# Squares of h summed by accumulating DMAs instead of GpSimd's adds, in the first FFN block of a cross-attention and FFN kernel

## The chip, the cores and the metric

The kernel runs on one core of a Trainium2 chip. The metric is the device time of one execution in microseconds. The kernel before takes 501.43 us (median of 3 runs, 501.38 to 501.5).

## The reference

`x` and `ctx_2048` are 16 batches of 128 x 512 float32. Two layers are added to x, the second on the result of the first:

```
x = x + attention(layernorm(x), ctx, ctx)     # scores: sigmoid(Q^T K / sqrt(128)), contracted over the 128 rows
gate, up = split(layernorm(x) @ quant(w_gate_up).T)
h  = silu(gate) * up                          # 2048 columns
hn = h * rsqrt(mean(h*h) + eps)               # rms norm over the 2048 columns
x = x + hn @ quant(w_proj).T
```

`quant` makes weights ternary: in groups of 64 values, a scale (the mean magnitude) and each value rounded to -1, 0 or 1 times it, in bf16. The change concerns mean(h*h).

## The kernel before, in words

The program is written for the five engines by hand: each engine has its own list of instructions, and semaphores with counted values (`wait_ge`, `then_inc`) order them. There is no planner.

The first stage takes the 16 batches one after another: layer norm, the attention's matmuls, and beside them the rounding and transposing of w_gate_up, one step of 256 rows per batch. Then come four FFN blocks of four token tiles (512 tokens) each. A block works in 16 chunks of 128 columns of h (`HC` = 16, written as `NJ` = 4 passes of `PER_J` = 4 chunks). For each chunk c, with p = c mod 2 naming one of two buffers:

- TensorE makes gate and up in `pair[p]` (L803).
- ScalarE writes silu(gate) to `silu[p]` (L402). VectorE multiplies it with up into `h[p]` (L652).
- A high part of h (`h_hi`) and the remainder (`h_lo`) are written: in block 0 by ScalarE (L416) and GpSimd (L287), in later blocks both by VectorE.
- ScalarE writes the square of h back into `silu[p]` (L417), and GpSimd adds it into `sq_acc` (L292), which it has set to zero before the block (L275). ScalarE's silu of chunk c waits, by `acc_ready`, for the add of chunk c-2, which reads the same buffer.

After the chunks TensorE multiplies h with w_proj, token tile by token tile (u = 0 to 3, L822). After u = 0 it sums the squares over the partitions with a column of ones (L831, one matmul for each of the four tiles); VectorE and GpSimd make `inv_rms` of it, and VectorE adds the scaled product to x (L695).

Block 0 also rounds w_proj. In VectorE's list an even chunk has, after h: `q_mask` (L499), `q_hat` (L504), `q_minus` (L508), `group_scales` of the next step (L479), `q_plus` (L512), `round_scales` (L485); an odd chunk has, after h, `q_sign` (L516) and `magnitudes` (L490). The last step has its sign in the even chunk. ScalarE spreads the scales in the even chunks (`half_b` L334 and `scale_b` L336), and copies the transposed weights out (`wp_out` L436). TensorE transposes them after the even chunks (L729), the last set inside u = 0. GpSimd issues the loads of w_proj (`load_wp`, L224) in odd chunks, when `q_sign` has let go of the buffer. These loads turn float32 in HBM into bf16 in SBUF. SyncE's queue carries x, ctx, the stores and the DMA transposes, nothing of this change.

`normed[1]`, a buffer of 128 x 512 float32, serves the attention stage and is idle in the FFN blocks.

Of the kernel before, what the change touches and what calls it, by code (L numbers as in the profile page):

```python
# [10 lines left out]
ALU = mybir.AluOpType  # L11
# [3 lines left out]
P = 128  # L15
# [15 lines left out]
def alone(engine, semaphore, value, made, count):  # L31


    engine.wait_ge(made, count)
    wait(engine, semaphore, value)
# [9 lines left out]
def xattn_ffn(nc, x, ctx, w_gate_up, w_proj, out):  # L45
# [3 lines left out]
    HC = H // P  # L49
# [8 lines left out]
    PER_J = 4  # L58
    NJ = HC // PER_J
# [5 lines left out]
    with ExitStack() as stack:  # L65
# [6 lines left out]
        def sem(name):  # L72
            return stack.enter_context(nc.semaphore(name))
# [5 lines left out]
        normed = [sb(f"normed{i}", [P, D], F32) for i in range(2)]  # L79
# [11 lines left out]
        ones = sb("ones", [P, 1], F32)  # L91
# [22 lines left out]
        with ExitStack() as phase2:  # L114
# [3 lines left out]
            silu = [sb(f"silu{i}", [P, TOK], F32, phase2) for i in range(2)]  # L118
            h = [sb(f"h{i}", [P, TOK], F32, phase2) for i in range(2)]
            sq_acc = sb("sq_acc", [P, TOK], F32, phase2)  # L120
# [4 lines left out]
        w_bank = psum("w_bank", [P, 2 * D], BF16)  # L125
        x_bank = psum("x_bank", [P, 2 * D], F16)
        attn_out, vt_bank = acc
        ss_bank = w_bank[:, 0:2 * TPB].bitcast(F32)


# [11 lines left out]
        wt_done, wt_ready = sem("wt_done"), sem("wt_ready")  # L142
        s_stats2, var2_ready, rstd2_ready, x2_ready = sem("s_stats2"), sem("var2_ready"), sem("rstd2_ready"), sem("x2_ready")
        x2_turned = sem("x2_turned")
        x2h_ready, x2l_ready, xt_done, xt_ready = sem("x2h_ready"), sem("x2l_ready"), sem("xt_done"), sem("xt_ready")
        gate_done, up_done, silu_ready, h_ready = sem("gate_done"), sem("up_done"), sem("silu_ready"), sem("h_ready")
        hh_ready, hl_ready, sq_ready, acc_ready = sem("hh_ready"), sem("hl_ready"), sem("sq_ready"), sem("acc_ready")
# [3 lines left out]
        ZEROED = 2  # L151
# [60 lines left out]
        @block.gpsimd  # L212
        def _(pool):
            def load_w(n, p):

                wait(pool, w_quant, n - 1)
                src = wg_rows[n] if isinstance(n, int) else wg_rows[bass.ds(n, 1)].rearrange("a p t d -> (a p) t d")
                pool.dma_start(w_in[p][:, :].rearrange("p (t d) -> p t d", t=2), src).then_inc(wt_in[p], 16)

            def load_wp(j, f):  # L220

                wait(pool, w_quant, j * 2 + (GU_STEPS + f - 1))
                src = wp_rows[f, j] if isinstance(j, int) else wp_rows[f, bass.ds(j, 1)].rearrange("a p c -> (a p) c")
                pool.dma_start(w_in[f][:, :], src).then_inc(wt_in[f], 16)  # L224

            def rstd_of(b, p):
                pool.wait_ge(var_ready, b + 1)
                nc.gpsimd.tensor_tensor(rstd[p][:, :], var_eps[p][:, :], neg_half[:, 0:1], ALU.pow).then_inc(rstd_ready, 1)  # L228

            def rstd2_of(t):  # L230
                pool.wait_ge(var2_ready, t + 1)
                nc.gpsimd.tensor_tensor(rstd2[:, :], var_eps2[:, :], neg_half[:, 0:1], ALU.pow).then_inc(rstd2_ready, 1)

            def x2_low(t, rows, parts):
                pool.wait_ge(x2h_ready, t + 1)
                nc.gpsimd.tensor_tensor(parts[:, 1, :], rows[:, :], parts[:, 0, :],
                                        ALU.subtract).then_inc(x2l_ready, 1)

            load_w(0, 0)
            load_w(1, 1)  # L240
            nc.gpsimd.memset(ident[:, :], 0.0).then_inc(ident_made, 1)
            pool.wait_ge(ident_made, 1)
            nc.gpsimd.affine_select(out=ident[:, :], in_=ident[:, :], compare_op=ALU.not_equal, fill=1.0, base=0,
                                    pattern=[[-1, P]], channel_multiplier=1).then_inc(ident_made, 1)
            pool.wait_ge(consts_made, 2)
            rstd_of(0, 0)
            rstd_of(1, 1)

            def slot(b, p):
                if ln2_slot(b - 1):  # L250
                    t = b - 1 - LN2_AT
                    x2_low(t, x2_early[t % 2], x2_parts_early[t % 2])
                if not isinstance(b, int) or b + 2 <= LAST:
                    rstd_of(b + 2, p)
                if ln2_slot(b):
                    rstd2_of(b - LN2_AT)
                if isinstance(b, int) and b == LAST:
                    load_wp(0, 0)
                elif not isinstance(b, int) or b >= 1:
                    load_w(b + 1, 1 - p)  # L260

            for b in range(4):
                slot(b, b % 2)
            with pool.Fori(2, LOOPED // 2) as i:
                slot(i * 2, 0)
                slot(i * 2 + 1, 1)
            for b in range(LOOPED, B):
                slot(b, b % 2)

            def ffn_block(b):  # L270
                first = isinstance(b, int) and b == 0
                last = isinstance(b, int) and b == BLOCKS - 1

                alone(pool, ss_done, b, consts_made, 2)
                nc.gpsimd.memset(sq_acc[:, :], 0.0).then_inc(acc_ready, ZEROED)  # L275
                if first:
                    load_wp(0, 1)

                def chunks(j, more=False):

                    for cc in range(PER_J):
                        g = b * HC + j * PER_J + cc
                        if more and cc in (1, 3):
                            load_wp(j + 1, cc // 2)
                        if first:
                            pool.wait_ge(hh_ready, g + 1)
                            nc.gpsimd.tensor_tensor(row(h_lo, j * PER_J + cc), h[cc % 2][:, :],  # L287
                                                    row(h_hi, j * PER_J + cc).bitcast(F32),
                                                    ALU.subtract).then_inc(hl_ready, 1)
                        pool.wait_ge(sq_ready, g + 1)  # L290
                        pool.wait_ge(acc_ready, g + (b + 1) * ZEROED)
                        nc.gpsimd.tensor_tensor(sq_acc[:, :], sq_acc[:, :], silu[cc % 2][:, :], ALU.add).then_inc(acc_ready, 1)  # L292
                        if cc == 0 and not first and not last:
                            rstd2_of((b + 1) * TPB + j)
                        if cc == 1 and not first and not last:
                            x2_low((b + 1) * TPB + j, normed[0], x2_parts)

                if first:
                    with pool.Fori(0, NJ - 1) as j:
                        chunks(j, True)  # L300
                    chunks(NJ - 1)
                    rstd2_of(TPB)
                    x2_low(TPB, normed[0], x2_parts)
                    rstd2_of(TPB + 1)
                else:
                    with pool.Fori(0, NJ) as j:
                        chunks(j)
                pool.wait_ge(ms_ready, b + 1)
                nc.gpsimd.tensor_tensor(inv_rms[:, :], mean_sq[:, :], neg_half[:, :], ALU.pow).then_inc(inv_ready, 1)
                if first:  # L310
                    for t in range(TPB + 1, 2 * TPB):
                        if t > TPB + 1:
                            rstd2_of(t)
                        x2_low(t, normed[0], x2_parts)

            ffn_block(0)
            with pool.Fori(1, BLOCKS - 1) as b:
                ffn_block(b)
            ffn_block(BLOCKS - 1)
# [3 lines left out]
        def _(act):  # L323
# [66 lines left out]
            def ffn_block(b):  # L390
                first = isinstance(b, int) and b == 0
                last = isinstance(b, int) and b == BLOCKS - 1

                def chunks(j, end=False):

                    for cc in range(PER_J):
# [1 line left out]
                        p = cc % 2  # L398
                        act.wait_ge(gate_done, g + 1)

                        act.wait_ge(acc_ready, g + (b * ZEROED + 1))
                        nc.scalar.activation(silu[p][:, :], pair[p][:, 0, :], ACT.Silu,  # L402
                                             scale=1.0 / X_SCALE).then_inc(silu_ready, 1)
                        if first and cc in (0, 2):
# [15 lines left out]

                if first:
                    chunks(0)
                    with act.Fori(1, NJ - 1) as j:
                        chunks(j)
                    chunks(NJ - 1, end=True)
                    for u in range(TPB):
                        x2_high(TPB + u, normed[0], x2_parts)
                else:
                    with act.Fori(0, NJ) as j:
                        chunks(j)  # L430
# [276 lines left out]
        def _(pe):  # L707
# [76 lines left out]
            def ffn_block(b, at):  # L784
# [27 lines left out]
                for u in range(TPB):  # L812
# [12 lines left out]
                    last.then_inc(proj_done, 1)  # L825
                    if u == 0:

                        pe.wait_ge(acc_ready, (b + 1) * (HC + ZEROED))
                        wait(pe, ms_ready, b)
                        for v in range(TPB):  # L830
                            ss = nc.tensor.matmul(ss_bank[:, v:v + 1], sq_acc[:, v * P:(v + 1) * P], ones[:, :],  # L831
                                                  start=True, stop=True)
                        ss.then_inc(ss_done, 1)


# [23 lines left out]
```

## Time and profile before

| | before |
|---|---|
| median of 3 runs | 501.43 us |
| profiled execution | 501.44 us |
| its span | 499.7 us |
| TensorE busy | 481.2 us (96%) |
| VectorE busy | 313.8 us (63%) |
| ScalarE busy | 208.9 us (42%) |
| GpSimd busy | 194.3 us (39%) |

The span is the time from the first to the last instruction of the profiled execution. Busy shares are means over stages with different limits; the stretch that counts here is the first FFN block. In the profile PE is TensorE's matmuls, DVE is VectorE, ACT is ScalarE, POOL is GpSimd. The time of a DMA "to landing" runs from the start of the instruction that issues it until its semaphore has its full count.

### The profile page before, as it was taken

How to read it: one execution, taken by the hardware profiler on the slowest of the kernel's cores; microseconds unless marked ns; L12 is line 12 of the kernel's file. 1: busy time of each engine (PE TensorE's matmuls, PEld its weight loads, DVE VectorE, ACT ScalarE, POOL GpSimd, SP SyncE). 2: the span in 40 equal slices, each digit the busy share in tenths (PEclk: the TensorE clock that was granted, in tenths of full speed). 3: DMA queues.
4: the chain of work that ended last, by engine and by line, in shares of the span. 5: the costliest groups of instructions: out<-in, count | busy, mean ns of one | idle time of the engine just before them, and what ended most of it. 6: DMA issues, size and time to landing. Idle time of an engine off the chain costs nothing.

```text
span 499.7 us, 7316 instructions
## 1 busy us (share of the span) xinstructions
PE 481.2 (96%) x2122; PEld 268.3 (54%) x2122; DVE 313.8 (63%) x521; ACT 208.9 (42%) x288; POOL 194.3 (39%) x166
## 2 busy tenths in 40 slices
PE   8999999999998788799999999999999999999997
PEld 3445444455443333488544458844446874444785
DVE  4999988899689988932577761057775114545311
ACT  3777667676875576421234330024332003333100
POOL 2222212244057576652266561045565103454300
PEclk9999999999998999899999999999999999999999
DMA  7344454432121121014111110101111100000011
GB/s 181 107 92 105 91 118 106 84 86 42 22 44 22 21 33 30 0 21 108 40 21 21 21 22 21 43 21 21 21 21 21 42 21 22 0 0 0 1 42 42
DMA packets 25103, 22.21 MB, mean 44 GB/s; under 512 B 13824, under 2 KB 17920, under 8 KB 25088
## 3 DMA queue, kind: packets, MB, share of 16 engines
q1 hardware_dynamic: 19584, 15.73, 11.1%
q0 software_dynamic: 5504, 6.29, 8.7%
q8 instruction: 8, 0.13, 0.1%
q14 instruction: 7, 0.06, 0.0%
HBM read 20.97 MB, written 4.19 MB: 50 GB/s over the span
## 4 chain that ended last, share of the span: by engine, by line
PE 79%; DVE 7%; issue 7%; ACT 3%; DMA 2%; POOL 1%; DVEq 0%; ACTq 0%; SPq 0%; POOLq 0%
PE pair L803 33%; PE acc L822 23%; PE acc L737 10%; PE pair L721 10%; DVE w_q L499 3%; ACT half_b L334 1%; DMA X<-x 1%; PE w_bank L729 1%; PE acc L712 1%; DVE w_q L504 1%; DVE h L652 1%; DMA w_in<-w_proj 1%; ACT silu L417 1%; PE w_bank L831 1%; DVE w_q L512 1%
## 5 line engine op out<-in xcount | busy, mean ns | idle before, releaser
L803 PE MATMUL pair<-x2T,WT 128*128 128x512 f16 (+1 forms) x1024 | 226.2, 383 | 0.0
L803 PEld LDWEIGHTS pair<-x2T,WT 128*128 x1024 | 100.5, 99 | 121.1 <-issue 5.0
L292 POOL TENSOR_TENSOR sq_acc<-sq_acc,silu 128x512 f32<-128x512 f32 x64 | 99.2, 1551 | 125.9 <-ACT silu L417 125.9
L822 PE MATMUL acc<-WpT,h_hi 128*128 128x512 f32 x256 | 100.9, 394 | 0.0
L822 PE MATMUL acc<-WpT,h_lo 128*128 128x512 f32 x256 | 99.7, 390 | 0.0
L652 DVE TENSOR_TENSOR h<-silu,pair 128x512 f32<-128x512 f32 x64 | 43.9, 686 | 49.8 <-PE pair L803 44.1
L417 ACT ACTIVATE silu<-h 128x512 f32<-128x512 f32 x64 | 40.2, 628 | 82.3 <-DVE h L652 82.3
L402 ACT ACTIVATE silu<-pair 128x512 f32<-128x512 f32 x64 | 37.9, 591 | 85.0 <-PE pair L803 85.0
L737 PE MATMUL acc<-scores,VT 128*128 128x512 f32 x128 | 58.4, 599 | 0.4 <-DVE X L473 0.4
L721 PE MATMUL pair<-C,normed 128*128 128x512 f32 x128 | 57.7, 593 | 0.2 <-DVE normed L468 0.2
L695 DVE SCALAR_TENSOR_TENSOR X<-acc,inv_rms,X 128x512 f32<-128x512 f32 (+1 forms) x16 | 12.0, 751 | 69.4 <-PE acc L822 64.4
L822 PEld LDWEIGHTS acc<-WpT,h_hi 128*128 128x128 f32 x256 | 48.1, 188 | 10.3
L822 PEld LDWEIGHTS acc<-WpT,h_lo 128*128 128x128 f32 x256 | 48.1, 188 | 9.9
L662 DVE TENSOR_TENSOR h_lo<-h,h_hi 128x512 f32 x48 | 49.6, 1033 | 4.9
L228 POOL TENSOR_TENSOR rstd<-var_eps,neg_half 128x1 f32<-128x1 f32 x16 | 14.1, 883 | 68.9 <-DVE var_eps L462 68.9
L372 ACT ACTIVATE scores<-pair 128x1024 f32<-128x1024 f32 x32 | 32.3, 1023 | 16.3 <-PE pair L721 16.3
L737 PEld LDWEIGHTS acc<-scores,VT 128*128 128x128 f32 x128 | 23.1, 190 | 24.0 <-issue 24.0
L721 PEld LDWEIGHTS pair<-C,normed 128*128 128x128 f32 x128 | 23.1, 190 | 23.6 <-issue 23.0
L334 ACT ACTIVATE half_b<-w_scale 128x1024 bf16<-128x1024 bf16 x24 | 25.3, 1052 | 12.9 <-DVE w_scale L485 12.9
L479 DVE TENSOR_REDUCE w_sum<-w_in 128x16 f32<-128x1024 bf16 x24 | 28.8, 1199 | 2.4 <-DMA w_in<-w_proj 1.9
L287 POOL TENSOR_TENSOR h_lo<-h,h_hi 128x512 f32 (+1 forms) x16 | 23.1, 1442 | 14.1 <-ACT h_hi L416 14.0
L729 PE MATMUL w_bank<-identb,w_q 128*128 128x128 bf16 x192 | 14.9, 221 | 13.0 <-DVE w_q L516 13.0
(58 smaller groups left out, 393.4 us busy)
## 6 DMA issues: line engine op xcount, KB each, us to landing
X<-x SPq DMA_DIRECT2D x16, 256.0 KB, 2.9
C<-ctx SPq DMA_DIRECT2D x16, 256.0 KB, 2.7
w_in<-w_gate_up POOLq DMA_DIRECT2D x16, 256.0 KB, 3.9
out<-X SPq DMA_DIRECT2D x16, 256.0 KB, 2.0
w_in<-w_proj POOLq DMA_DIRECT2D x8, 256.0 KB, 4.0
x2T<-x_parts SPq DMA_TRANSPOSE x12, 3.0
```

The costliest lines, as they stand in the source:

```text
L292: nc.gpsimd.tensor_tensor(sq_acc[:, :], sq_acc[:, :], silu[cc % 2][:, :], ALU.add).then_inc(acc_ready, 1)
L334: nc.scalar.activation(half_b[:, :].rearrange("p (g e) -> p g e", e=GROUP), s, ACT.Copy, scale=0.5).then_inc(wb_ready, 1)
L372: nc.scalar.activation(scores[p][:, 2 * i:2 * i + 2, :], pair[i][:, :, :], ACT.Sigmoid, scale=float(S) ** -0.5).then_inc(sig_ready, 1)
L402: nc.scalar.activation(silu[p][:, :], pair[p][:, 0, :], ACT.Silu, scale=1.0 / X_SCALE).then_inc(silu_ready, 1)
L417: nc.scalar.activation(silu[p][:, :], h[p][:, :], ACT.Square).then_inc(sq_ready, 1)
L479: nc.vector.tensor_reduce(w_sum[:, :], w_in[p][:, :].rearrange("p (g e) -> p g e", e=GROUP), AX.X, ALU.add, apply_absolute_value=True).the ...
L652: nc.vector.tensor_tensor(h[p][:, :], silu[p][:, :], pair[p][:, 1, :], ALU.mult).then_inc(h_ready, 1)
L662: nc.vector.tensor_tensor(row(h_lo, c), h[p][:, :], row(h_hi, c).bitcast(F32), ALU.subtract).then_inc(hl_ready, 1)
L721: last = nc.tensor.matmul(pair[i][:, r, :], normed[p][:, n], C[p][:, :], start=True, stop=True)
L737: last = nc.tensor.matmul(attn_out[:, :], VT[p][:, n * P:(n + 1) * P], scores[p][:, n, :], start=(n == 0), stop=(n == KD - 1))
L803: last = nc.tensor.matmul(pair[p][:, side, :], w[:, k * P:(k + 1) * P], rows, start=(k == 0 and part == 0), stop=(k == KD - 1 and part == 1))
L822: last = nc.tensor.matmul(acc[u % 2][:, :], rows[:, c, u * P:(u + 1) * P], WpT[:, c, :], start=(c == 0 and part == 0), stop=(c == HC - 1 a ...
```

## The change

In block 0 GpSimd issues, for each chunk, a DMA from `silu[p]` to one of two sums: `sq_acc` for even chunks, `normed[1]` for odd ones. The DMAs of chunks 0 and 1 copy, the others add (`accum_op`). Each sum has a semaphore: a DMA waits for the one before it on the same sum, the silu of chunk c waits for the DMA of chunk c-2, and TensorE waits for both sums before L831's successor, where two matmuls per tile, one for each sum, accumulate. The memset of `sq_acc` is left out in block 0. GpSimd's and ScalarE's loops over the chunks of block 0 are written out. Blocks 1 to 3 do as before, with counts moved.

```
+        sq_sums = [sq_acc, normed[1]]
+        sq_summed = [sem(f"sq_summed{i}") for i in range(2)]
...
+            def square_sum(c):
+                if c < 2:
+                    pool.dma_start(sq_sums[c % 2][:, :], silu[c % 2][:, :]).then_inc(sq_summed[c % 2], 16)
+                else:
+                    pool.wait_ge(sq_summed[c % 2], 16 * (c // 2))
+                    pool.dma_start(sq_sums[c % 2][:, :], silu[c % 2][:, :], accum_op=ALU.add).then_inc(sq_summed[c % 2], 16)
...
-                alone(pool, ss_done, b, consts_made, 2)
-                nc.gpsimd.memset(sq_acc[:, :], 0.0).then_inc(acc_ready, ZEROED)
                 if first:
                     load_wp(0, 1)
+                else:
+                    alone(pool, ss_done, b, consts_made, 2)
+                    nc.gpsimd.memset(sq_acc[:, :], 0.0).then_inc(acc_ready, ZEROED)
...
                         pool.wait_ge(sq_ready, g + 1)
-                        pool.wait_ge(acc_ready, g + (b + 1) * ZEROED)
+                        if first:
+                            square_sum(j * PER_J + cc)
+                            continue
+                        pool.wait_ge(acc_ready, g + b * ZEROED - HC)
                         nc.gpsimd.tensor_tensor(sq_acc[:, :], sq_acc[:, :], silu[cc % 2][:, :], ALU.add).then_inc(acc_ready, 1)
...
-                    with pool.Fori(0, NJ - 1) as j:
+                    for j in range(NJ - 1):
                         chunks(j, True)
...
-                        act.wait_ge(acc_ready, g + (b * ZEROED + 1))
+                        if not first:
+                            act.wait_ge(acc_ready, g + b * ZEROED - (HC + 1))
+                        elif j * PER_J + cc >= 2:
+                            act.wait_ge(sq_summed[p], 16 * ((j * PER_J + cc) // 2))
...
-                    with act.Fori(1, NJ - 1) as j:
+                    for j in range(1, NJ - 1):
...
-                        pe.wait_ge(acc_ready, (b + 1) * (HC + ZEROED))
+                        sums = sq_sums if first else [sq_acc]
+                        if first:
+                            pe.wait_ge(sq_summed[0], 16 * (HC // 2))
+                            pe.wait_ge(sq_summed[1], 16 * (HC // 2))
+                        else:
+                            pe.wait_ge(acc_ready, b * (HC + ZEROED))
                         wait(pe, ms_ready, b)
                         for v in range(TPB):
-                            ss = nc.tensor.matmul(ss_bank[:, v:v + 1], sq_acc[:, v * P:(v + 1) * P], ones[:, :],
-                                                  start=True, stop=True)
+                            for i, part in enumerate(sums):
+                                ss = nc.tensor.matmul(ss_bank[:, v:v + 1], part[:, v * P:(v + 1) * P], ones[:, :],
+                                                      start=(i == 0), stop=(i == len(sums) - 1))
```

## Rows read from the trace of the kernel before

**Rows 1.** The page's chain that ended last: shares of the span by engine.

```profile
PE 79%; DVE 7%; issue 7%; ACT 3%; DMA 2%; POOL 1%; DVEq 0%; ACTq 0%; SPq 0%; POOLq 0%
```

**Rows 2.** First block by window: us, engines' busy us (instructions), PE clock, DMA share, GB/s.

```profile
132.00:212.00 80.00, 66.98 (x342) 31.25 (x341) 70.10 (x85) 49.95 (x74) 47.26 (x37) 0.96 0.18 27
```

**Rows 3.** VectorE's timeline: start us, us, engine line op out<-in, idle before.

```profile
142.66 1.28 DVE L512 TENSOR_TENSOR w_q<-w_q,w_abs 128x1024 bf16<-128x1024 bf16 x1
...
153.65 0.68 DVE L652 TENSOR_TENSOR h<-silu,pair 128x512 f32<-128x512 f32 x1
...
157.06 2.17 DVE L499 TENSOR_TENSOR w_q<-w_abs,half_b 128x1024 bf16<-128x1024 bf16 x1 [0.34 <-ACT half_b L334]
159.26 0.69 DVE L504 TENSOR_TENSOR w_q<-w_q,scale_b 128x1024 bf16<-128x1024 bf16 x1
159.99 1.64 DVE L508 TENSOR_TENSOR w_q<-w_q,w_abs 128x1024 bf16<-128x1024 bf16 x1
...
163.36 0.68 DVE L652 TENSOR_TENSOR h<-silu,pair 128x512 f32<-128x512 f32 x1
```

**Rows 4.** GpSimd's timeline in the same period.

```profile
155.57 0.57 POOL L224 DMA_DIRECT2D w_in<-w_proj  x1 [2.53 <-ACT h_hi L416]
156.17 1.28 POOL L287 TENSOR_TENSOR h_lo<-h,h_hi 128x512 f32 x1
157.40 1.27 POOL L292 TENSOR_TENSOR sq_acc<-sq_acc,silu 128x512 f32<-128x512 f32 x1
159.51 1.57 POOL L287 TENSOR_TENSOR h_lo<-h,h_hi 128x512 f32 x1 [0.84 <-ACT h_hi L416]
```

**Rows 5.** Timeline of all engines ahead of the block's first chunk: VectorE and GpSimd.

```profile
130.79 0.59 POOL L224 DMA_DIRECT2D w_in<-w_proj  x1 [6.67 <-DVE w_q L516]
...
131.10 0.69 DVE L499 TENSOR_TENSOR w_q<-w_abs,half_b 128x1024 bf16<-128x1024 bf16 x1
...
131.92 0.69 DVE L504 TENSOR_TENSOR w_q<-w_q,scale_b 128x1024 bf16<-128x1024 bf16 x1
...
132.65 0.69 DVE L508 TENSOR_TENSOR w_q<-w_q,w_abs 128x1024 bf16<-128x1024 bf16 x1
```

**Rows 6.** ScalarE's timeline: silu of chunks 2, 4 and 14, and an h_hi.

```profile
145.71 0.58 ACT L402 ACTIVATE silu<-pair 128x512 f32<-128x512 f32 x1
...
155.42 0.58 ACT L402 ACTIVATE silu<-pair 128x512 f32<-128x512 f32 x1
...
158.69 0.62 ACT L416 ACTIVATE h_hi<-h 128x512 f32 x1
...
204.03 0.58 ACT L402 ACTIVATE silu<-pair 128x512 f32<-128x512 f32 x1
```

**Rows 7.** The page's DMA lines: bytes of HBM; issues xcount, KB each, us to landing.

```profile
HBM read 20.97 MB, written 4.19 MB: 50 GB/s over the span
...
X<-x SPq DMA_DIRECT2D x16, 256.0 KB, 2.9
C<-ctx SPq DMA_DIRECT2D x16, 256.0 KB, 2.7
...
out<-X SPq DMA_DIRECT2D x16, 256.0 KB, 2.0
w_in<-w_proj POOLq DMA_DIRECT2D x8, 256.0 KB, 4.0
```

**Rows 8.** The chain in order of time, from the block's end on: start us, us, what.

```profile
210.13 1.68 DVE w_q L516
211.86 0.62 PE w_bank L729 x8
...
218.00 0.79 PE w_bank L831 x8
...
240.72 55.27 PE pair L803 x256
```

**Rows 9.** GpSimd's timeline: the add of the block's last chunk.

```profile
215.39 1.29 POOL L292 TENSOR_TENSOR sq_acc<-sq_acc,silu 128x512 f32<-128x512 f32 x1
```

More of the change, by code:

```diff
@@ L290, in chunks @@
                         pool.wait_ge(sq_ready, g + 1)
-                        pool.wait_ge(acc_ready, g + (b + 1) * ZEROED)
+                        if first:
+                            square_sum(j * PER_J + cc)
+                            continue
+                        pool.wait_ge(acc_ready, g + b * ZEROED - HC)
                         nc.gpsimd.tensor_tensor(sq_acc[:, :], sq_acc[:, :], silu[cc % 2][:, :], ALU.add).then_inc(acc_ready, 1)
-                        if cc == 0 and not first and not last:
+                        if cc == 0 and not last:
                             rstd2_of((b + 1) * TPB + j)
-                        if cc == 1 and not first and not last:
+                        if cc == 1 and not last:
                             x2_low((b + 1) * TPB + j, normed[0], x2_parts)
                 if first:
-                    with pool.Fori(0, NJ - 1) as j:
+                    for j in range(NJ - 1):
                         chunks(j, True)
```

## The prediction

> **What bounds the kernel now.** I read the chain of waits first, then the busy times by stretch, then the instructions of each engine in order of time. The chain is TensorE for 79% of the span [rows 1], and most of what is not TensorE lies in one place, the first FFN block, about 132 to 212 us. There VectorE is busy 70.10 of 80 us and TensorE 66.98 [rows 2]: this block does in VectorE, beside h, the ternary rounding of w_proj, and it is the stretch in which a faster VectorE shortens the end. From 212 us on TensorE runs through, so time saved or lost before 212 us reaches the end whole.
>
> The block repeats every two chunks. From one odd h (L652) at 153.65 to the next at 163.36 are 9.71 us [rows 3], and from the silu of chunk 2 at 145.71 to that of chunk 14 at 204.03 are six such periods of 9.72 us [rows 6]. In a period the chain goes from the odd h through ScalarE (h_hi, the square, the next even silu, half_b) to the mask L499 3.41 us later, then 6.30 us in VectorE (mask, hat, minus, group sums, plus, scales) to the next odd h [rows 3]. Two of these VectorE instructions are stretched. The mask takes 2.17 us and minus 1.64 us, where the same instructions took 0.69 each at 131.10 and 132.65, with GpSimd reading no tensor [rows 3, 5]. Both have two operands in SBUF, and both end about 0.55 us after a GpSimd instruction: the mask at 159.23 behind the add, which ended at 158.67, and minus at 161.63 behind the h_lo subtraction, which ended at 161.08 [rows 3, 4]. So each waits until GpSimd is through. The mask's wait is the add's doing (with h_lo ahead of it), and minus's is h_lo's, which stays.
>
> **What the change removes.** Sixteen adds of some 1.3 us (1.27 at 157.40 [rows 4]) leave GpSimd in this block; the 48 of the other blocks stay. What that is worth is the stretch on the path. From mask to hat it was 2.20 us against 0.82 undisturbed: 1.38 us a period [rows 3, 5]. Minus is freed by the shift: with the mask short, minus is over 2.27 us after the mask's start (0.82, 0.73 and 0.72 [rows 5]), while the even h_lo, set by ScalarE, starts 2.45 us after it (159.51 against 157.06) [rows 3, 4]. That takes off 0.95 more. Plus may then wait for h_lo in its place, 0.6 at most, as at 142.66 (1.28 us for 0.69) [rows 3]. By this alone the period falls to 3.41 + 6.30 - 1.38 - 0.95 = 7.4, or 8.0 with the new wait. TensorE puts in a floor next to it: 55.27 / 16 = 3.45 us a chunk, twice, and one set of transposes at 0.62 makes 7.5 [rows 8].
>
> **What it adds: a DMA in the loop.** The silu of chunk c writes the buffer that holds the square of chunk c-2, so ScalarE now waits until that chunk's DMA has landed. In program order: the even silu starts at S; its h_hi starts at S + 3.27 and the h_lo behind it at S + 4.09 (155.42, 158.69, 159.51) [rows 4, 6]; h_lo, undisturbed, holds GpSimd for 1.23 (156.17 to 157.40) [rows 4]; then GpSimd issues the DMA at S + 5.32. It lands L later, and ScalarE starts the next even silu about 0.06 after (an estimate for the wake-up). The period can't be shorter than 5.38 + L. Behind the waiting silu stand half_b, scale_b, the copy of WpT and h_hi on ScalarE, and for half_b waits the mask: the whole loop. The odd chunk has more room: its h_lo starts 2.52 us after the odd h and its DMA is issued 3.75 after it (156.17 and 157.40 against 153.65) [rows 3, 4]; with the silu ahead of h (about 0.65) that loop is 4.4 + L, so a landing 1 us later behind the w_proj load on the same queue costs nothing. GpSimd's new waits for the previous sum of the same parity are over by then, since the silu between needed it; behind them the load and h_lo are not held. The w_proj load, issued 1.92 us after the odd h (155.57), lands 4.0 us later [rows 4, 7], still about 1 us ahead of its group sums in the new period.
>
> **L, the unknown price.** No accumulating DMA is in the trace. Bounds: a store of 256 KB from SBUF lands in 2.0 us, issued by SP; the w_proj load, issued by GpSimd like the sums and in as many rows of 2 KB, in 4.0 [rows 7]. That load converts: the kernel reads 20.97 MB from HBM, 8.39 of them x and ctx, so 24 loads of 256 KB written read 12.58 MB, twice what they write [rows 7]. An accumulating DMA also reads two bytes for each one written, the square and the old sum. So the load is the nearest row, with HBM as its source. What HBM costs: X<-x takes 2.9 and out<-X 2.0 for equal bytes [rows 7], 0.9 at most. That gives 3.1 to 4.0; I take L = 3.6. Upwards it is open: an adder that halves the rate of the load could reach 8.0 (twice 4.0); downwards the store's 2.0.
>
> The Trainium skill, "DMA: Bandwidth & Descriptors" (Anatomy of one DMA), gives about 2.0 us plus the bytes over 436 GB/s for a DMA issued by GpSimd: 2.6 us for 256 KB as an estimate from that page, and the time would be that of the first rival below. The trace does not follow it on the nearest transfer, which takes 4.0 us [rows 7] where the page's formula, with 512 KB read, gives 3.2.
>
> **The sum.** With L = 3.6 the period is 8.98: six periods save 6 x 0.74 = 4.4. The stretch from chunk 0 to chunk 2 ends with plain copies and loses the stretched plus at 142.66: 0.6 [rows 3]. At the block's end, transposes wait for the last sign: 211.86 - 204.03 = 7.83 after the silu of chunk 14 [rows 6, 8]. Now the mask is undisturbed, plus is over at S + 4.6 ahead of h_lo, h_lo ends at about 5.8 and sign 0.55 behind it, with no add between (sign took 1.68 because of it [rows 8]): 6.4, a gain of 1.4. Against that, chunk 15's DMA is issued where the add started, 3.53 after the transposes' start (215.39 - 211.86), and TensorE wants the sum 6.14 after it (218.00) [rows 8, 9]. It lands at 3.53 + L, the wake-up 0.06 behind, so TensorE stands L - 2.55 = 1.05 us, with u = 1 to 3 behind it. The sum of squares takes two matmuls where it took one: 0.79 once more [rows 8]. The memset that leaves (before the block) and the loops written out hide behind waits of GpSimd for sign and h_hi; without that cover they would be worth a few tenths. So 4.4 + 0.6 + 1.4 - 1.05 - 0.8 = 4.6, and in general 29.8 - 7 L. From the profiled execution's 501.44 (span 499.7 and 1.7 around it) this makes 496.8; the median of the runs, 501.43, is the same.
>
> **Rivals.**
> - The DMA is quick, L up to 2.6: the loop is bound by VectorE and TensorE again, period 7.5 to 8.0. At 2.6: 29.8 - 18.2 = 11.6, so 489.8. For it: the store's 2.0. Against: what the load takes over a store on the same bytes written.
> - The DMA takes the place of what it removed, L from 4.1 to 4.4: 500.3 to 502.4, no change. For it: the load's own 4.0 with a little for the adding.
> - Slower: the accumulation is slow. From L = 4.26 on, the wait of the even silu and TensorE's wait at the sum of squares cost more than the stretched mask did. At L = 5.0 the period is 10.4 and the time 506.6; at 8.0 it is 13.4 and 527.6. For it: no row shows the adder's rate. Against: reading two for one is what the load does at 4.0.
> - The change doesn't free the mask, because h_lo alone (or scale_b, which reads beside it) keeps it stretched: the period stays near 9.7, the end gains nothing, and the stall and the matmuls cost 1.9: 503.3. Against: the mask ends 0.56 after the add, not after h_lo [rows 3, 4].
>
> **Chances.** L between 2.9 and 4.1, my case: 0.50. Quick DMA: 0.12. No change: 0.12. Slow accumulation: 0.23. Mask not freed: 0.03. A change under 0.2% (1 us) can't be told from none here. Faster 0.62, same 0.12, slower 0.26. My case alone runs from 491.9 (L = 2.9: 9.5 less) to 500.3. The range for 8 in 10 takes in half of the quick case and the nearer half of the slow one: 490.5 to 507.
>
> **What would show it.** L402 waiting for the sum's DMA in the even chunks from 4 to 14; the DMA's landing near 3.6; odd h to odd h about 9.0; mask near 0.8; TensorE idle about 1 us before the first block's sum of squares, which then counts 16 instructions where L831 has 8. If masks stay near 2.2, the cause I give is wrong; if the period is 5.4 + L with another L, only the size is.

## The result, and the profile after

The changed kernel takes 495.68 us (median, 494.7 to 497.06) against 501.47 us of the kernel before: ratio 0.9887, 95% interval 0.9859 to 0.9914. The profiled execution took 495.0 us, 6.44 less than that of before. The four executions lie in two pairs, 494.7 and 495.0 us at a mean granted TensorE clock of 1.000 and 496.36 and 497.06 us at 0.997, and the median falls between them.

The page's chain by engine, which answers to [rows 1], and the first block's window, which answers to [rows 2] (columns as there):

```profile
PE 82%; issue 6%; DMA 4%; POOL 4%; DVE 3%; ACT 1%; DVEq 0%; POOLq 0%; ACTq 0%
```

```profile
132.00:212.00 80.00, 71.43 (x386) 36.40 (x384) 58.10 (x93) 53.83 (x78) 39.84 (x42) 1.00 0.45 79
```

VectorE's work in the window has gone from 70.10 to 58.10 us, and in the chain DMA and GpSimd have risen to 4% each, from 2% and 1%, and VectorE has fallen from 7% to 3%. Who ends the waits now is seen on ScalarE, in the silu of chunks 2, 4, 6, 8 and 14, which answer to [rows 6] (the last bracket is the idle time ahead, and what ended it):

```profile
145.64 0.58 ACT L418 ACTIVATE silu<-pair 128x512 f32<-128x512 f32 x1
...
154.57 0.60 ACT L418 ACTIVATE silu<-pair 128x512 f32<-128x512 f32 x1 [1.28 <-DMA sq_acc<-silu]
...
163.11 0.60 ACT L418 ACTIVATE silu<-pair 128x512 f32<-128x512 f32 x1 [0.86 <-DMA sq_acc<-silu]
...
171.63 0.60 ACT L418 ACTIVATE silu<-pair 128x512 f32<-128x512 f32 x1 [0.85 <-DMA sq_acc<-silu]
...
197.11 0.60 ACT L418 ACTIVATE silu<-pair 128x512 f32<-128x512 f32 x1 [0.84 <-DMA sq_acc<-silu]
```

From chunk 4 on each even silu waits for the DMA of the sum. From chunk 2 to chunk 14 are 51.47 us, 8.58 a period where it was 9.72; the first of the six periods takes 8.93, the other five 8.51 on average. VectorE in one of these periods, odd h to odd h, answers to [rows 3]:

```profile
168.93 0.67 DVE L668 TENSOR_TENSOR h<-silu,pair 128x512 f32<-128x512 f32 x1
...
173.30 0.69 DVE L515 TENSOR_TENSOR w_q<-w_abs,half_b 128x1024 bf16<-128x1024 bf16 x1 [0.35 <-ACT half_b L347]
174.25 0.69 DVE L520 TENSOR_TENSOR w_q<-w_q,scale_b 128x1024 bf16<-128x1024 bf16 x1 [0.26 <-ACT scale_b L349]
174.97 0.69 DVE L524 TENSOR_TENSOR w_q<-w_q,w_abs 128x1024 bf16<-128x1024 bf16 x1
...
176.71 0.74 DVE L528 TENSOR_TENSOR w_q<-w_q,w_abs 128x1024 bf16<-128x1024 bf16 x1
...
177.45 0.68 DVE L668 TENSOR_TENSOR h<-silu,pair 128x512 f32<-128x512 f32 x1
```

Mask and minus are at 0.69 us, from 2.17 and 1.64, and plus at 0.74. GpSimd in the same period answers to [rows 4]; L277 is the issue of an accumulating DMA:

```profile
170.51 0.56 POOL L226 DMA_DIRECT2D w_in<-w_proj  x1 [1.32 <-DVE w_q L532]
171.07 1.29 POOL L297 TENSOR_TENSOR h_lo<-h,h_hi 128x512 fp32r<-128x512 f32 x1
172.29 0.91 POOL L277 DMA_DIRECT2D normed<-silu  x1
175.64 1.26 POOL L297 TENSOR_TENSOR h_lo<-h,h_hi 128x512 fp32r<-128x512 f32 x1 [2.44 <-ACT h_hi L432]
176.86 0.87 POOL L277 DMA_DIRECT2D sq_acc<-silu  x1
```

The page's DMA lines, with [rows 7] (xcount, KB each, us to landing):

```profile
w_in<-w_proj POOLq DMA_DIRECT2D x8, 256.0 KB, 4.0
sq_acc<-silu POOLq DMA_DIRECT2D x8, 256.0 KB, 3.2
normed<-silu POOLq DMA_DIRECT2D x8, 256.0 KB, 3.7
```

The block's end, in the chain in order of time and on TensorE, answers to [rows 8 and 9]:

```profile
203.52 0.62 PE L745 MATMUL w_bank<-identb,w_q 128*128 128x128 bf16 x8 [0.85 <-DVE w_q L532]
```

```profile
207.05 3.25 DMA normed<-silu
210.30 0.14 issue
210.44 1.92 PE w_bank L853 x16
...
234.26 55.27 PE pair L819 x256
```

The last DMA is issued 3.53 us after the transposes' start, where the add had been, and TensorE begins the sum of squares 6.92 us after it, where it was 6.14. These lines make up the gain: six periods 58.32 - 51.47 = 6.85; all up to the silu of chunk 2 (145.71 and 145.64), 0.07; from the silu of chunk 14 to the transposes 7.83 - 6.41 = 1.42; TensorE's wait - 0.78; sixteen matmul instructions for eight - 1.13. Together 6.43, for 6.44 measured. TensorE's granted clock is no part of it, though it differs: before, it is 0.52 and 0.63 in 156 to 158 and 158 to 160 us and 0.50 and 0.68 in 204 to 206 and 206 to 208, so for most of these at the lower of its two levels (1.2 GHz), and in the changed kernel it is 1.00 through the block. The period with the first drop takes 9.71 us, like the mean of the six, and the stretch with the second takes 7.83, where the run with the loops alone (below), at a clock of 1.00, takes 209.77 - 201.95 = 7.82.

### The profile page after: what moved, and what is told of

Read it like the earlier page. It is cut to its first block, busy times and chain, and to the rows that moved or that the text cites. A ratio compares the mean times of both kernels' runs of the same rounds, so it can differ in the third digit from the quotient of the medians.

```text
span 493.3 us, 7252 instructions
## 1 busy us (share of the span) xinstructions
PE 479.4 (97%) x2130; PEld 268.5 (54%) x2130; DVE 295.3 (60%) x521; ACT 210.0 (43%) x288; POOL 181.8 (37%) x165
## 4 chain that ended last, share of the span: by engine, by line
PE 82%; issue 6%; DMA 4%; POOL 4%; DVE 3%; ACT 1%; DVEq 0%; POOLq 0%; ACTq 0%
PE pair L819 34%; PE acc L838 22%; PE pair L737 11%; PE acc L753 11%; POOL h_lo L297 2%; DMA w_in<-w_proj 2%; PE acc L728 2%; DMA sq_acc<-silu 1%; PE w_bank L745 1%; PE acc L780 1%; PE w_bank L853 1%; DVE w_q L532 1%; POOL normed L277 1%; DMA normed<-silu 1%; DVE h L668 1%
## 5 line engine op out<-in xcount | busy, mean ns | idle before, releaser
L819 PE MATMUL pair<-x2T,WT 128*128 128x512 f16 (+1 forms) x1024 | 223.0, 379 | 0.0
L305 POOL TENSOR_TENSOR sq_acc<-sq_acc,silu 128x512 f32<-128x512 f32 x48 | 77.3, 1610 | 128.1 <-ACT silu L433 128.1
L678 DVE TENSOR_TENSOR h_lo<-h,h_hi 128x512 f32 x48 | 46.2, 963 | 4.9
L297 POOL TENSOR_TENSOR h_lo<-h,h_hi 128x512 fp32r<-128x512 f32 x16 | 21.1, 1316 | 22.8 <-ACT h_hi L432 22.7
L349 ACT ACTIVATE scale_b<-w_scale 128x1024 bf16<-128x1024 bf16 x24 | 25.1, 1044 | 0.0
```

The costliest lines, as they stand in the source:

```text
L678: nc.vector.tensor_tensor(row(h_lo, c), h[p][:, :], row(h_hi, c).bitcast(F32), ALU.subtract).then_inc(hl_ready, 1)
L819: last = nc.tensor.matmul(pair[p][:, side, :], w[:, k * P:(k + 1) * P], rows, start=(k == 0 and part == 0), stop=(k == KD - 1 and part == 1))
```

## The experiments

Theory A is the prediction's: GpSimd's adds hold up VectorE's instructions with two operands in SBUF, the DMAs take that away, and a landing of L makes the period 5.38 + L. B, C, D and E are rivals, named in the expectations. Ratios are to the kernel before on the same chip, with their 95% interval in brackets behind them.

**The loops alone.**

```
-                    with pool.Fori(0, NJ - 1) as j:
+                    for j in range(NJ - 1):
...
-                    with act.Fori(1, NJ - 1) as j:
+                    for j in range(1, NJ - 1):
```

> The kernel before with only GpSimd's and ScalarE's loops over block 0's chunks written out; the adds stay. Theory A (the adds hold up VectorE's two-operand instructions; the DMAs remove that): writing out only moves the w_proj load and the odd h_lo and add behind it some 0.35 us earlier (1.57 us after the odd h in the changed kernel against 1.92 before), so the mask still ends 0.55 us behind the add, about 0.35 us earlier in each of six periods: 2 us, 499.4, mask about 1.8 us. Theory B (the gain comes from the written-out loops, not from the missing adds): most of the 6.4 us, 495 to 496.

Measured: 500.18 us (498.9 to 500.82), ratio 0.9965 (0.9948 to 0.9981). The period is (201.95 - 145.70) / 6 = 9.38, 0.34 under before. One odd chunk on GpSimd, and the mask beside it on VectorE:

```profile
173.60 0.57 POOL L224 DMA_DIRECT2D w_in<-w_proj  x1 [2.19 <-DVE w_q L516]
174.19 1.29 POOL L287 TENSOR_TENSOR h_lo<-h,h_hi 128x512 fp32r<-128x512 f32 x1
175.42 1.28 POOL L292 TENSOR_TENSOR sq_acc<-sq_acc,silu 128x512 f32<-128x512 f32 x1
```

```profile
175.43 1.82 DVE L499 TENSOR_TENSOR w_q<-w_abs,half_b 128x1024 bf16<-128x1024 bf16 x1 [0.34 <-ACT half_b L334]
```

The add ends at 176.70 and the mask at 177.25, 0.55 behind it, as before the change. So the stretch follows the add when the add moves, and B falls: the loops are worth 1.4 us of the medians (2.1 in the profiled executions), not the gain. The prediction had put these at nothing. Between this run and the changed kernel only the sums differ: 500.18 - 495.68 = 4.5 us is what the DMAs are worth once the loops are written out.

**No sums at all.** The memset of `sq_acc` comes back so that TensorE has something to read.

```
                         if first:
-                            square_sum(j * PER_J + cc)
                             continue
...
-                        elif j * PER_J + cc >= 2:
-                            act.wait_ge(sq_summed[p], 16 * ((j * PER_J + cc) // 2))
```

> The changed kernel without any summing of squares in block 0: no DMAs, no adds, none of their waits; the eight matmuls over the sums stay (on a buffer of zeros and one with old contents). It shows what the block does without adds and without the DMA's latency. Theory A (after the change the period is 5.38 plus the landing, 8.5): the period falls to TensorE's and VectorE's 7.5 to 8.0, TensorE's stall of 0.8 goes: 6 x 0.7 + 0.8 = about 5 us under the changed kernel's 495.0, 490. Theory C (VectorE and ScalarE set the period of 8.5 themselves, the DMA's wait is only the last to end): 494.2, the stall alone.

Measured: 487.75 us (487.45 to 488.2), ratio 0.9715 (0.9683 to 0.9747). The silu of chunks 8 and 10:

```profile
167.97 0.58 ACT L416 ACTIVATE silu<-pair 128x512 f32<-128x512 f32 x1
...
175.54 0.58 ACT L416 ACTIVATE silu<-pair 128x512 f32<-128x512 f32 x1
```

The period is 7.57. The block's other work needs no more, so in the changed kernel the DMAs, not VectorE or ScalarE, make it 8.58: C falls here. The time came out 2 us below the 490 named, mostly since the period lies at the lower end of the 7.5 to 8.0.

**Four buffers.** DMAs and all their traffic stay; only the wait moves back by two chunks.

```
+        silu4 = [silu[0][:, :], silu[1][:, :], x2T[:, 6, :].bitcast(F32), x2T[:, 7, :].bitcast(F32)]
...
-                        elif j * PER_J + cc >= 2:
-                            act.wait_ge(sq_summed[p], 16 * ((j * PER_J + cc) // 2))
+                        elif j * PER_J + cc >= 4:
+                            act.wait_ge(sq_summed[p], 16 * ((j * PER_J + cc) // 2 - 1))
```

> The changed kernel with four buffers for the squares in block 0 in place of two (the third and fourth in slots of x2T that are idle then): the silu of chunk c waits for the DMA of chunk c-4. All DMAs stay. Theory A: no silu waits for a DMA, the period falls to 7.5 to 8.0, TensorE's stall at the end stays: about 4 us under the changed kernel's 495.0, 491. Theory C, or that the DMAs' traffic itself slows the loop: 495.

Measured: 489.6 us (488.63 to 492.52), ratio 0.9759 (0.971 to 0.9808). The silu of chunks 4, 8 and 12, and TensorE at the sum of squares (chunks 2, 6, 10 and 14 write the new buffers, by edits that are left out here):

```profile
152.63 0.58 ACT L420 ACTIVATE silu<-pair 128x512 f32<-128x512 f32 x1
...
167.76 0.58 ACT L420 ACTIVATE silu<-pair 128x512 f32<-128x512 f32 x1
...
183.04 0.58 ACT L420 ACTIVATE silu<-pair 128x512 f32<-128x512 f32 x1
```

```profile
203.93 0.35 PE L855 MATMUL w_bank<-ones,sq_acc 128*128 128x1 f32 x2 [0.78 <-DMA normed<-x2T]
```

The period is 30.41 / 4 = 7.60 with every DMA still there, as long as without them. It was the wait for the landing, and not traffic, that held the changed kernel at 8.58; the stall at the end, 0.78, stays as A has it.

**Memsets for adds.** GpSimd is kept busy but reads nothing.

```
-                        nc.gpsimd.tensor_tensor(sq_acc[:, :], sq_acc[:, :], silu[cc % 2][:, :], ALU.add).then_inc(acc_ready, 1)
+                        if first:
+                            nc.gpsimd.memset(x2T[:, 5:8, :].bitcast(F32), 0.0).then_inc(acc_ready, 1)
+                        else:
+                            nc.gpsimd.tensor_tensor(sq_acc[:, :], sq_acc[:, :], silu[cc % 2][:, :], ALU.add).then_inc(acc_ready, 1)
```

> The kernel before with its loops written out (as e1_unrolled), each of block 0's adds replaced by a memset of 1536 elements on an idle buffer: GpSimd is held for about as long (some 1.4 us) but reads nothing; the sum of squares of block 0 is left out. Theory A (it is GpSimd's reading that holds VectorE's second operand): the mask is held by h_lo at most, about 0.7 to 1.0 us, minus is over ahead of h_lo, the period is 7.5 to 8.0 and the time 488 to 491. Rival D (GpSimd's being busy, or its writing, is what holds VectorE): masks stay near 1.8 to 2.2 and the time near that of e1_unrolled, 499.

Measured: 488.05 us (487.32 to 488.22), ratio 0.9715 (0.9683 to 0.9748); the period is (192.00 - 145.73) / 6 = 7.71. Two memsets on GpSimd, and VectorE beside them:

```profile
166.32 1.39 POOL L293 MEMSET x2T<- 128x1536 f32 x1
...
170.32 1.39 POOL L293 MEMSET x2T<- 128x1536 f32 x1
```

```profile
166.86 0.88 DVE L488 TENSOR_SCALAR w_scale<-w_sum 128x16 bf16<-128x16 f32 x1
...
170.50 0.69 DVE L502 TENSOR_TENSOR w_q<-w_abs,half_b 128x1024 bf16<-128x1024 bf16 x1 [0.34 <-ACT half_b L337]
```

The mask runs its 0.69 us inside a memset that is longer than the add it replaces. A GpSimd that is busy, or writes, doesn't hold the mask, and D falls. The add also computes, which no run separates from its reading; with that said, GpSimd's reading is what holds the mask. This is what the Trainium skill states, "SBUF — State Buffer" (Who interferes with whom): a VectorE instruction with two SBUF inputs contends with a GpSimd instruction that reads SBUF, not with one that only writes it. The trace agrees, with 0.69 here against 1.82 beside the add.

**Copies for accumulating DMAs.**

```
-                    pool.dma_start(sq_sums[c % 2][:, :], silu[c % 2][:, :], accum_op=ALU.add).then_inc(sq_summed[c % 2], 16)
+                    pool.dma_start(sq_sums[c % 2][:, :], silu[c % 2][:, :]).then_inc(sq_summed[c % 2], 16)
```

> The changed kernel with each of its sixteen DMAs a plain copy (no accumulation, so block 0's sum of squares is left out); all waits as they are. It halves what a DMA reads. Theory A (the landing L sets the period, 5.38 + L, and L is longer than a copy's by the second read): the copies land in 2.2 to 2.5 us, as the copy of chunk 0 did (2.2), the period is 7.6 to 7.9 and the time 489 to 491. Rival E (the landing is a fixed latency of a DMA issued by GpSimd, and adding costs nothing): landing 3.2, period 8.5, time 495.

Measured: 488.31 us (487.89 to 488.9), ratio 0.9736 (0.9708 to 0.9763); the period is (191.75 - 145.99) / 6 = 7.63. The page's DMA lines, and one issue on GpSimd:

```profile
sq_acc<-silu POOLq DMA_DIRECT2D x8, 256.0 KB, 2.2
normed<-silu POOLq DMA_DIRECT2D x8, 256.0 KB, 2.9
```

```profile
174.26 0.55 POOL L277 DMA_DIRECT2D sq_acc<-silu  x1
```

The adding, with its second read, costs 1.0 us of landing on the even chunks (3.2 to 2.2); GpSimd's issue is 0.32 longer with it (0.87 to 0.55), and how much of the 1.0 comes from that isn't shown. E falls. 5.38 + 2.2 = 7.58 happens to be the period of the other work too, so this run doesn't test the sum 5.38 + L by itself; its even silus show no wait for a DMA from chunk 6 on, and the time is 0.6 us above that of the kernel without sums.

**A second DMA.**

```
             def square_sum(c):
+                wait(pool, copied, 16 * c)
+                pool.dma_start(x2T[:, 7, :].bitcast(F32), silu[c % 2][:, :]).then_inc(copied, 16)
                 if c < 2:
...
+                            act.wait_ge(copied, 16 * (j * PER_J + cc - 1))
                             act.wait_ge(sq_summed[p], 16 * ((j * PER_J + cc) // 2))
```

> The changed kernel with a second DMA per chunk: a copy of the same squares into an idle slot, issued ahead of the sum's DMA on the same queue; the next silu waits for both. Theory A: the sum is issued 0.57 us later and its packets stand behind the copy's, so it lands about 0.9 us later by the clock of the loop; the period goes from 8.5 to about 9.4, and TensorE's stall grows by as much: 495.0 + 7 x 0.9 = 501 to 502, the whole gain of the change. Theory C (the loop has slack behind the DMA): 495 to 496.

Measured: 500.33 us (499.15 to 502.51), ratio 0.9974 (0.9955 to 0.9993): nearly the whole gain is gone. The silu of chunks 2 and 14, an even pair of issues, and the page's line of the sum's DMA:

```profile
146.01 0.58 ACT L422 ACTIVATE silu<-pair 128x512 f32<-128x512 f32 x1
...
201.09 0.60 ACT L422 ACTIVATE silu<-pair 128x512 f32<-128x512 f32 x1 [1.44 <-DMA sq_acc<-silu]
```

```profile
169.71 0.59 POOL L275 DMA_DIRECT2D x2T<-silu  x1
170.29 0.92 POOL L280 DMA_DIRECT2D sq_acc<-silu  x1
```

```profile
sq_acc<-silu POOLq DMA_DIRECT2D x8, 256.0 KB, 3.2
```

The period is 55.08 / 6 = 9.18. The sum's DMA is issued 0.58 later and still lands 3.2 us after its issue: 5.38 + 0.58 + 3.2 = 9.16. A's loop holds upwards too, but the 0.9 us expected for the delay was too much: the copy's packets cost the sum behind them nothing that the landing shows. Per us of delay the time went up (500.33 - 495.68) / 0.58 = 8, near the prediction's 7, with each median uncertain by about 1 us.

**Four buffers with another end.** The last chunk goes to GpSimd's adder, and so does the joining of the two sums.

```
+                if c == HC - 1:
+                    pool.wait_ge(sq_summed[1], 16 * (HC // 2 - 1))
+                    nc.gpsimd.tensor_tensor(normed[1][:, :], normed[1][:, :], silu4[c % 4],
+                                            ALU.add).then_inc(tail, 1)
+                    pool.wait_ge(sq_summed[0], 16 * (HC // 2))
+                    pool.wait_ge(tail, 1)
+                    nc.gpsimd.tensor_tensor(sq_acc[:, :], sq_acc[:, :], normed[1][:, :],
+                                            ALU.add).then_inc(tail, 1)
...
+                            pe.wait_ge(tail, 2)
```

> e3_four_buffers with another end: the last chunk's squares are added by GpSimd, which then adds the two sums into one, so TensorE waits for no DMA and needs four matmuls in place of eight. Theory A: the stall of 0.8 us and the second set of matmuls, 1.1 us, go: 1.9 us under e3_four_buffers (489.6), 487.7; the two adds end about 6.1 us after the transposes' start, just when TensorE wants the sum, so up to 0.3 may be left. Rival: the adds hold up what GpSimd has to do next (the layer norm of the next tiles) and the gain is lost: 489.6.

Measured: 487.11 us (486.88 to 487.57), ratio 0.9713 (0.9687 to 0.9739), 2.5 us under the four buffers alone, whose own scatter is 3.9 us. TensorE at the sum of squares:

```profile
203.42 1.05 PE L863 MATMUL w_bank<-ones,sq_acc 128*128 128x1 f32 x8 [0.16 <-POOL sq_acc L281]
```

The stall went from 0.78 to 0.16, and eight instructions are left of sixteen. From the silu of chunk 14 to the product behind the sum of squares the traces take 13.62 us (190.72 to 204.34), where the four buffers alone took 15.10 (190.61 to 205.71): 1.48 us is what the new end is worth there. Of the rest, 1.4 us between the two profiled executions lies behind the sum of squares, where in the trace of the four buffers alone the granted clock is 0.76 in 205 to 212 us and matmuls take up to 0.63 us instead of 0.39. This version keeps the whole computation and beats both kernels.

**And the last sign freed.**

```
+                            if g == HC - 2:
+                                pool.wait_ge(w_quant, STEPS)
                             pool.wait_ge(hh_ready, g + 1)
```

> e6_four_tail with one more wait: GpSimd's h_lo of chunk 14 comes after the last q_sign, which before took 1.67 us in place of 0.69 because it stood behind that h_lo. Theory A: sign ends 1.0 us earlier, TensorE's transposes start 0.86 us earlier (it was idle that long before them): 486.9. Rival: h_lo of chunk 14, now later, holds up the plus or the last h in its place, or the two last adds come later than TensorE wants them: 487.7 or more.

Measured: 486.82 us (486.1 to 487.08), ratio 0.9705 (0.9678 to 0.9732). The last sign, 1.66 us in the changed kernel, and TensorE at the sum of squares:

```profile
195.51 0.69 DVE L545 SCALAR_TENSOR_TENSOR w_q<-w_in,w_q 128x512 uint32<-128x512 uint32 x1
```

```profile
202.57 1.05 PE L865 MATMUL w_bank<-ones,sq_acc 128*128 128x1 f32 x8 [0.16 <-POOL sq_acc L281]
```

The sign is freed as expected, TensorE no longer idles ahead of the transposes, and the sum of squares begins 0.85 us earlier in the trace (203.42 - 202.57). Of these the profiled executions keep 0.6 and the medians 0.3, and the runs of the two kernels overlap. Whether it is worth anything at the end of the kernel stays open.

## Why the prediction was right

**What bounds the block.** The step that GpSimd's adds stretch the mask is shown twice: the stretch follows the add by 0.55 us when the loops move it, and vanishes when GpSimd writes without reading, in the memsets. Minus was freed by the shift, as argued: h_lo starts 2.34 us after the mask (175.64 against 173.30), just as minus ends. The wait that plus might have had came to 0.05 us, not 0.6.

**The DMA in the loop.** The period was forecast as 5.38 + L. The runs give 8.58 at a landing of 3.2, 9.18 at 3.2 with 0.58 of delay, and at 2.2 the floor of 7.6, which was put at 7.5 to 8.0. That 8.58 fits to the hundredth is luck: the sum's DMA is issued 5.23 us after the silu where 5.32 was forecast (176.86 - 171.63), and the next silu starts 3.27 after that (180.13), which makes the settled period 8.5; the first period, where 3.73 us pass from the issue (150.84) to the silu (154.57), lifts the mean. Why that first accumulating DMA took longer isn't shown. The odd loop cost nothing from chunk 5 on, though its DMA lands in 3.7 us; the silu of chunk 3 waited 0.19 for its DMA.

**L.** This is the term that was mis-sized: 3.2 us on the even chunks for 3.6. The argument by bytes (two read for one written, as the w_proj load) put it between 3.1 and 4.0, and it came out at the lower end, where the whole difference of HBM is taken off. That is 0.4 a period, 2.4 us.

**The smaller terms.** Chunk 0 to 2 was to gain 0.6 and gained 0.04 (9.79 to 9.75 us from silu to silu). The fences show minus (L508, then L524), h_lo (L287, then L297) and, after the change, plus (L528), first before and then after the change:

```profile
140.35 0.69 DVE L508 TENSOR_TENSOR w_q<-w_q,w_abs 128x1024 bf16<-128x1024 bf16 x1
140.37 1.80 POOL L287 TENSOR_TENSOR h_lo<-h,h_hi 128x512 f32 x1 [2.20 <-ACT h_hi L416]
```

```profile
140.45 1.70 DVE L524 TENSOR_TENSOR w_q<-w_q,w_abs 128x1024 bf16<-128x1024 bf16 x1
...
143.20 0.68 DVE L528 TENSOR_TENSOR w_q<-w_q,w_abs 128x1024 bf16<-128x1024 bf16 x1
```

```profile
140.34 1.26 POOL L297 TENSOR_TENSOR h_lo<-h,h_hi 128x512 fp32r<-128x512 f32 x1 [2.07 <-ACT h_hi L432]
```

Before, minus came first and h_lo waited; after, h_lo came first and minus waited. Plus gained 0.6 as forecast and minus lost 1.0, of which about half counts: before the change the group sums behind minus had waited 0.48 us for the w_proj load anyway. The end of the block came out as forecast (6.41 for 6.4), TensorE's wait at 0.78 for 1.05, since the landing was 3.25, and the added matmuls at 1.13 for 0.79 (1.92 us for sixteen instructions where eight had 0.79 in the chain). From the first of these matmuls to the product behind them, before and after:

```profile
217.84 0.95 PE L831 MATMUL w_bank<-ones,sq_acc 128*128 128x1 f32 x8
218.65 0.49 PE L822 MATMUL acc<-WpT,h_hi 128*128 128x512 f32 x1
```

```profile
210.44 0.35 PE L853 MATMUL w_bank<-ones,sq_acc 128*128 128x1 f32 x2 [0.77 <-DMA normed<-silu]
...
212.21 0.47 PE L838 MATMUL acc<-WpT,h_hi 128*128 128x512 f32 x1
```

An instruction costs 0.10 to 0.11 us in both (0.81 for eight, 1.77 for sixteen), so eight more are 0.96. The rest is the overlap with the product ahead: before, the first of them began 0.16 us before that product had ended (218.00 in the chain), and after the change TensorE had stood idle. Without the error in L the forecast of 496.8 would have been 494 (7 x 0.4 = 2.8 less); the first interval and the matmuls took 0.9 of that back, and the profiled execution shows 495.0. So the forecast time is nearer than its terms: they missed in both directions.

**What was costed at nothing.** That the written-out loops hide behind waits, with "a few tenths" at most, was wrong for the kernel before: there they bring the load and the odd h_lo 0.35 us earlier in each of six periods, 2.1 us in the profiled executions and 1.4 in the medians. In the changed kernel that path is not the one that sets the period, so the two gains shouldn't add up; this is argued, since no run has the DMAs with the loops kept.

**The rivals.** The quick DMA would have been right at 2.2, the landing of a copy: the adding is what keeps it from that. The one of no change is like the second-DMA run: 0.58 us more on the loop, and 500.33. No run made the landing longer than that, so the prices of the slow one stay untested.

## What to carry to other kernels

Where a VectorE instruction with two SBUF operands takes a multiple of its usual time, look for a GpSimd instruction that reads and ends about half a microsecond before it, and take the reading away, not GpSimd's work as such. A DMA put in place of an instruction must be reckoned as a loop: from the buffer's writer, through issue and landing, back to the writer; if that loop is longer than the engines' period, add buffers first (6 us here, for two idle slots). At the end of a stage, where one result is waited for, GpSimd's own adds (1.28 us each here, and two were needed) bring the result sooner than an accumulating DMA (3.25).

## What the runs showed of the hardware that was not expected

- An accumulating DMA of 256 KB within SBUF lands 3.2 us after its issue, a copy of the same bytes 2.2; GpSimd is held for 0.87 us by the one and 0.55 by the other.
- A memset on GpSimd held a small `tensor_scalar` on VectorE: 0.88 us in place of 0.16, ended at 167.74 with the memset's end at 167.71, though the two-operand mask ran its 0.69 beside a memset.
- A loop over registers on GpSimd put the issue of a load 1.92 us after the odd h, written-out code 1.57 to 1.58.
- Which of two instructions 0.02 to 0.11 us apart came first decided 0.6 to 1.0 us of stretch.
